# Token stage of a fused token-mix, attention and MLP kernel: the copies of x move to the end of ScalarE's turn, one turn ahead of their use

## The chip, the cores and the metric

The kernel runs on one core of a Trainium2 chip. Its time is the device time of one execution in microseconds (us). For the kernel before it is the median of three runs. The profile is that of one further execution. The engines are named as in the profile: PE is TensorE, DVE is VectorE, ACT is ScalarE, POOL is GpSimd, SP is SyncE, which here only issues DMAs.

## The reference, cut to what matters

32 samples are computed. Only the token part and the beginning of the attention part concern the change; the rest (solving the landmark systems, the output of the attention, the gated MLP) comes in later phases that the change leaves alone.

```python
# token part, for each sample: x is (64 channels, 256 tokens, 4 heads)
q, k, v = proj(Wq), proj(Wk), proj(Wv)           # 64 -> 64 channels, for each head
ew = exp(w_bias * mask); ek = exp(k)
y = sigmoid(q) * (ew @ (ek * v)) / (ew @ ek)
h = layernorm(y @ out_w + out_b + flatten(x)) * ln_g + ln_b      # (256 tokens, 256)
# the 128 text tokens are appended: 384 tokens
xn = layernorm(concat(h, txt))
Q, K, V = xn @ Wq.T + bq, xn @ Wk.T + bk, xn @ Wv.T + bv         # 16 heads of 16
C_Q, C_K = squared distances of Q and K to the landmarks (rows of K)
Phi_Q, Phi_K = exp(-C_Q / temperature), exp(-C_K / temperature)
W = Phi_K[landmarks] + REG * I;  Z = Phi_K.T @ V and the sums of Phi_K
```

## The kernel before, in words

`systems_phase` (L426) is the token stage. It is written for a number of landmark slots; with these inputs the version with 16 slots runs, in which CH is 2. Each engine has a program of its own, and each of these is a call of `pipeline` (L85): a list of steps, each with a skew, gone through once in a turn. In turn t a step with skew s works on sample t - s. The first `peel` turns and the last `peel - 2` ones are written out, and those between are a hardware loop over pairs of turns. Steps stand in the order in which the engine executes them, and engines meet through semaphores alone: `ready[stage]` counts the matmul jobs of a stage that are done, `free[stage]` counts how often its PSUM bank has been emptied, and a wait names the sample whose count it wants (`back=2` is the sample two before). PSUM has eight banks; five of them go round among the jobs in the order of the list `order` (L477), and `Ring.wait` (L121) works out from the skews whose emptying a job has to await.

TensorE's turn is `order`: the k and v projections of x (kv, L574 and L577), q (L589, L591), the two mixes den and num (L605), the distances cq, the turned kernels t (L686), the transpose xt of the normed tokens (L636, L638), the product z (L699), the projections ak and aq (L402), the token output h with the residual (L615, L619, L624), the projection v (L402) and the distances ck (L674, L675).

Matmuls are done in fp32r, in which an fp32 value is carried as a rounded part and a remainder. For x this is made as follows. SP loads x twice, into both halves of the partitions of X (`load_x`, L519, two DMAs of 256 KB), and X has two buffers. ScalarE's `split_x` (L714) writes XS, which is X rounded and turned from token-major to head-major (L718, all 128 partitions, read in steps of four elements), and XO, the same thing for the first 64 partitions (L720, read again from X; the two partitions behind them hold ones for the biases). VectorE's `low_x` (L943) then replaces the upper 64 partitions of XS by the remainder, X - XS (L945). XS and XO have two buffers each, and are read on TensorE by kv, q and h. So `split_x` waits for h of the sample two before, and `load_x` for both readers of X, through `xs_low` and `xo_made`.

ScalarE's turn after that: the exponentials of k and q (L728, L734), the second norm (`norm2`, L750), the kernels of K (`kernels_k`, L788), `split_x`, the first norm (`norm1`, L742), the rounded part of the transposed tokens (`take_xt`, L758), the kernels of Q (L796), then three passes for each of K and Q (`take`, L774 to L777). VectorE's: ek * v (L866), the end of the inverse square root (L386 to L392), the clamps of ck (L977), the denominator (L875), the clamps of cq, the copies of the turned kernels (`take_turned`, L986), the remainder of the transposed tokens (`low_xt`, L925), the reciprocals (`inverse`, L882), y (L890), `low_x`, statistics of h and txt (L900), the remainder of K (`low`, L938), the product and sum for z (`right_sides`, L997 to L1008), the remainder of Q, the additions to v (L953), statistics (L908) and the start of the inverse square root. POOL does the affine part of the first norm (L815, L820), the systems (L826, L830), the remainders of the squares (L841) and the landmarks' operands (L851). SP's turn is: load txt, store z, load x, store h, store the systems, store PQ.

The lists of steps with their skews, which set all this:

```python
pipeline(sy, [(2, load_txt), (6, store_z), (0, load_x), (3, store_h), (5, store_w), (5, store_pq)], peel=8)
pipeline(act, [(1, exp_k), (1, exp_q), (3, norm2), (4, kernels_k), (0, split_x), (2, norm1),
               (3, take_xt), (4, kernels_q), (3, take("ak")), (3, take("aq"))], peel=6)
```

Of the kernel before, what the change touches and what calls it, by code (L numbers as in the profile page):

```python
# [7 lines left out]
ACT = mybir.ActivationFunctionType  # L8
# [8 lines left out]
C, L, HT = 64, 256, 4  # L17
M = C * HT
NT = 3
# [65 lines left out]
def pipeline(eng, stages, peel=4):  # L85

    def turn(t, pair, u):  # L90
        for skew, step, *more in stages:
            if isinstance(t, int) and not 0 <= t - skew < N + sum(more):
                continue
            step(Sample(t - skew, pair + (u - skew) // 2, (u - skew) % 2))

    for t in range(peel):
        turn(t, t // 2, t % 2)
    with eng.Fori(peel // 2, N // 2) as pair:
        for u in range(2):
            turn(pair * 2 + u, pair, u)  # L100
    for t in range(N, N + peel - 2):
        turn(t, t // 2, t % 2)
# [323 lines left out]
def systems_phase(nc, ins, t, slots, spill):  # L426
# [4 lines left out]
    CH = HA // hpc  # L431
    CPO = CH // 2
    TL = T + slots
    TB = max(1, CH * P // 512)
    TW = CH * P // TB
    ZB = 1 if slots == SMALL else 2
# [3 lines left out]
    with ExitStack() as ctx, nc.Block() as block:  # L440
# [3 lines left out]
        def sem(name):  # L444
# [29 lines left out]
        Z = sb("z", [P, 2, CH, R])  # L474
        W = sb("w", [P, 2, CH, slots])

        order = ([("kv", 0, 1), ("kv", 1, 1), ("q", 0, 1), ("den", 0, 1), ("num", 0, 1)]  # L477
                 + [("cq", i, 4) for i in range(CH)] + [("t", i, 4) for i in range(NT * TB)]
                 + [("xt", 0, 3), ("xt", 1, 3)] + [("z", i, 4) for i in range(ZB)]
                 + [("ak", 0, 3), ("ak", 1, 3), ("aq", 0, 3), ("aq", 1, 3), ("h", 0, 1)]  # L480
                 + [("v", i, 3) for i in range(NT)] + [("ck", i, 3) for i in range(CH)])
        per = {stage: sum(1 for job in order if job[0] == stage) for stage, _, _ in order}
        ready = {s: Signal(sem("ready_" + s), n) for s, n in per.items()}
        free = {s: Signal(sem("free_" + s), n) for s, n in per.items()}
# [33 lines left out]
        def _(sy):  # L518
            def load_x(x):  # L519
                if x.follows(2):  # L520
                    sy.wait_ge(xs_low.sem, xs_low.upto(x, back=2))
                if x.follows(2):
                    sy.wait_ge(xo_made.sem, xo_made.upto(x, back=2))
                for half in (slice(0, C), slice(C, P)):
                    sy.dma_start(X[half, x.par, :, :].rearrange("p l h -> p (l h)"),
                                 ins["x"][bass.ds(x.s, 1)].rearrange("n c l -> c (n l)")).then_inc(x_loaded[x.par], 16)
# [25 lines left out]
            def store_z(x):  # L552
# [3 lines left out]
                    .then_inc(z_stored[x.par], 16)  # L556


            pipeline(sy, [(2, load_txt), (6, store_z), (0, load_x), (3, store_h), (5, store_w), (5, store_pq)],
                     peel=8)  # L560
            for stored in (h_stored, pq_stored, z_stored, w_stored):
                for i in range(2):
                    sy.wait_ge(stored[i], 16 * N // 2)
# [2 lines left out]
        def _(pe):  # L566
# [140 lines left out]
                       "den": lambda i: mix("den", 0), "num": lambda i: mix("num", 1)}  # L707
            step_of |= {s: (lambda i, s=s: project(s, i)) for s in ("ak", "aq")}
            step_of |= {s: (lambda i, s=s: distance(s, i)) for s in ("ck", "cq")}
            pipeline(pe, [(skew, step_of[stage](i)) for stage, i, skew in order], peel=6)  # L710

        @block.scalar
        def _(act):
            def split_x(x):  # L714
                act.wait_ge(x_loaded[x.par], 2 * dma_count(x))
                if x.follows(2):
                    act.wait_ge(ready["h"].sem, ready["h"].upto(x, back=2))
                act.activation(XS[:, x.par, :, :], X[:, x.par, :, :].rearrange("p l h -> p h l"), ACT.Copy)\  # L718
                    .then_inc(xs_high.sem, 1)
                act.activation(XO[0:C, x.par, :, :], X[0:C, x.par, :, :].rearrange("p l h -> p h l"), ACT.Copy)\  # L720
                    .then_inc(xo_made.sem, 1)

            def exp_k(x):
                for i in range(2):
# [72 lines left out]
                        .then_inc(pq_made.sem, 1)  # L797

            if CH == 2:
                pipeline(act, [(1, exp_k), (1, exp_q), (3, norm2), (4, kernels_k), (0, split_x), (2, norm1),  # L800
                               (3, take_xt), (4, kernels_q), (3, take("ak")), (3, take("aq"))], peel=6)
            else:
                pipeline(act, [(1, exp_k), (1, exp_q), (3, norm2), (0, split_x), (2, norm1), (4, kernels_q),
                               (3, take_xt), (3, take("ak")), (3, take("aq")), (3, kernels_k)], peel=6)

        @block.gpsimd
        def _(po):
# [46 lines left out]
                            a["bd_2"][:, i % CPO, :].rearrange("p (h k) -> p h k", h=hpc), ALU.mult)\  # L854
                            .then_inc(ll_made.sem, 1)

            pipeline(po, [(2, affine), (4, system), (3, low_square("ak")), (3, landmarks), (3, low_square("aq"))], peel=6)

        @block.vector
        def _(ve):  # L860
# [18 lines left out]
            def inverse(i):  # L879
                def step(x):  # L880
                    ve.wait_ge(free["den"].sem, free["den"].upto(x))
                    ve.reciprocal(DE[:, i, :], DE[:, i, :]).then_inc(de_made.sem, 1)  # L882
                return step
# [105 lines left out]
            def right_sides(x):  # L989
# [18 lines left out]
                    ve.tensor_scalar(own, own, t.reg[:, 1:2], None, ALU.mult).then_inc(z_made.sem, 1)  # L1008


            after, at_once = ([(4, clamp("ck"))], []) if CH == 2 else ([], [(3, clamp("ck"))])
            pipeline(ve, [(1, v_exp_k(0)), (1, v_exp_k(1)), (2, stats(2), 1)] + after + [
                (1, denominator), (4, clamp("cq")), (4, take_turned), (3, low_xt), (1, inverse(0)),
                (1, inverse(1)), (1, y), (0, low_x), (1, stats_before, 1), (3, low("ak")), (4, right_sides),
                (3, low("aq")), (3, take_v(0)), (3, take_v(1)), (3, take_v(2)),
                (1, stats(0), 1), (1, stats(1), 1)] + at_once, peel=6)


def solve_phase(nc, ins, t, slots, spill):
# [694 lines left out]
```

## Time and profile before

| | us |
|---|---|
| median of three runs | 1880.97 (1880.52 to 1880.98) |
| the profiled execution | 1878.32 |
| its span in the profile | 1876.70 |
| token stage in the trace, about | 24 to 880 |
| TensorE busy over the span | 1638.8 |
| VectorE busy | 1411.1 |
| ScalarE busy | 830.8 |
| POOL busy | 428.5 |

The span goes from the first to the last instruction in the trace of one execution. A row of a timeline gives the start, the time, the engine, the line and operation, output and inputs with their shapes, how many instructions the row merges, and in brackets how long the engine was idle ahead of it and what released it. The time of a merged row is that of all of its instructions together, with what they overlap counted once. Matmuls overlap, and their ends are modelled, so an idle time shown for TensorE can be some tenths shorter than the delay. A row of waits gives the engine and line that waited, what released it, the total, how many times, and the longest.

### The profile page before, as it was taken

Reading aid. Unit: us, or ns where it says so; the run is one execution under the profiler, and the core shown is the slowest. Engines: PE = TensorE matmul, PEld = TensorE weight load, DVE = VectorE, ACT = ScalarE, POOL = GpSimd, SP = SyncE. Lnnn points to the kernel's source line nnn. Section 1 sums busy time; section 2 is a strip of 40 time slices with the busy share of each in tenths; the row PEclk is TensorE's granted clock in tenths of the full one; section 3 lists DMA queues with packets and bytes.
Section 4 is the critical chain, followed back from the end, with each engine's and each line's share of the span. In section 5 each row is a group of like instructions: output and inputs, shape, how many; then the busy total and the mean of one; then the engine's idle time right before and its main releaser. Section 6 shows DMA issues by size and latency. Waiting matters only on the chain. (4 is left out here: it accounts for less than half of the span.)

```text
span 1876.7 us, 37062 instructions
## 1 busy us (share of the span) xinstructions
PE 1638.8 (87%) x11116; PEld 1585.7 (84%) x11116; DVE 1411.1 (75%) x4275; ACT 830.8 (44%) x1582; POOL 428.5 (23%) x532
## 2 busy tenths in 40 slices
PE   2899999999999999995007999999999999999997
PEld 2788888888888888885007999999999999999997
DVE  3788778888778888775975777777777777777773
ACT  3467666667666667643102333333333333333322
POOL 1243333443334443332310100110011011001100
PEclk9999999999999999998558999999999999999998
DMA  3122211121211122112010110111011111101110
GB/s 91 43 64 65 63 46 53 59 63 63 63 46 52 60 63 63 50 40 93 19 55 9 52 53 26 51 51 51 26 51 51 35 42 51 51 26 51 51 34 19
DMA packets 72824, 93.47 MB, mean 50 GB/s; under 512 B 31647, under 2 KB 51169, under 8 KB 72513
## 3 DMA queue, kind: packets, MB, share of 16 engines
q1 hardware_dynamic: 71184, 91.05, 16.1%
q10 hardware_dynamic: 1584, 1.77, 0.3%
q8 instruction: 24, 0.39, 0.1%
q14 instruction: 32, 0.25, 0.0%
HBM read 53.41 MB, written 39.39 MB: 49 GB/s over the span
## 5 line engine op out<-in xcount | busy, mean ns | idle before, releaser
L402 PE MATMUL bank<-w,b_hid 128*128 128x284 f32 x2304 | 334.3, 299 | 7.3 <-DVE b_hid L1479 7.0
L402 PEld LDWEIGHTS bank<-w,b_hid 128*128 128x128 f32 x2304 | 311.8, 189 | 15.0 <-DVE b_hid L1479 12.9
L402 PE MATMUL bank<-b_xt,w 128*128 128x384 f32 x1536 | 317.3, 342 | 0.0
L402 PEld LDWEIGHTS bank<-b_xt,w 128*128 128x128 f32 x1536 | 267.9, 189 | 0.0
L1402 ACT ACTIVATE b_hid<-bank 128x384 fp32r<-128x384 f32 x256 | 126.0, 492 | 258.2 <-PE bank L1337 258.2
L1436 POOL TENSOR_TENSOR b_yy<-b_yl,bz 128x272 f32<-128x272 f32 x32 | 23.2, 726 | 683.9 <-DMA b_yl<-y_spill 683.9
L1479 DVE SCALAR_TENSOR_TENSOR b_hid<-bank,b_hid 128x384 fp32r<-128x384 f32 x256 | 132.5, 550 | 18.9 <-ACT b_hid L1402 18.4
L1278 PE MATMUL bank<-b_yy,b_pq 128*128 128x136 f32 x384 | 52.6, 289 | 101.2 <-DMA b_pq<-pq_spill 101.2
L1278 PEld LDWEIGHTS bank<-b_yy,b_pq 128*128 128x128 f32 x384 | 49.9, 199 | 101.4 <-DMA b_pq<-pq_spill 101.4
L815 POOL TENSOR_TENSOR a_h<-a_h,a_ln_g 128x256 f32<-128x256 f32 x64 | 45.4, 733 | 391.3 <-ACT a_h L742 391.3
L841 POOL TENSOR_TENSOR a_ks<-a_kw,a_ks 128x400 fp32r<-128x400 f32 x64 | 102.0, 1593 | 82.7 <-ACT a_ks L777 82.7
L728 ACT ACTIVATE a_ek<-bank 128x256 f32<-128x256 f32 x64 | 24.6, 385 | 215.4 <-PE bank L577 215.4
L977 DVE TENSOR_SCALAR a_ck<-bank,a_ln 128x384 f32<-128x384 f32 (+1 forms) x128 | 80.1, 626 | 51.4 <-PE bank L675 45.7
L605 PE MATMUL bank<-a_ew,a_ek 128*128 128x256 f32 x512 | 117.4, 383 | 0.0
L402 PEld LDWEIGHTS bank<-a_attn_wv,a_xt 128*128 128x128 f32 x576 | 70.0, 188 | 47.6 <-DVE a_zm L997 47.5
L402 PE MATMUL bank<-a_attn_wv,a_xt 128*128 128x256 f32 x576 | 76.7, 287 | 35.6 <-DVE a_zm L997 35.6
L882 DVE RECIPROCAL a_de<-a_de 128x256 f32<-128x256 f32 x64 | 107.3, 1719 | 0.1
L605 PEld LDWEIGHTS bank<-a_ew,a_ek 128*128 128x128 f32 x512 | 96.2, 192 | 12.2
L402 PE MATMUL bank<-a_xt,a_attn_wk 128*128 128x400 f32 x384 | 79.2, 355 | 24.9 <-DVE a_xt L925 24.9
L1498 DVE TENSOR_TENSOR b_xt<-bank,b_xt 128x384 fp32r<-128x384 f32 x64 | 32.7, 552 | 85.1 <-ACT b_xf L1395 85.1
L402 PEld LDWEIGHTS bank<-a_xt,a_attn_wk 128*128 128x128 f32 x384 | 68.4, 190 | 30.8 <-DVE a_xt L925 30.7
L1420 ACT ACTIVATE b_e<-b_d 128x9 f32<-128x9 f32 x64 | 13.2, 206 | 171.1 <-DVE b_d L1538 161.7
(219 smaller groups left out, 4033.9 us busy)
## 6 DMA issues: line engine op xcount, KB each, us to landing
a_x<-in_x SPq DMA_DIRECT2D x64, 256.0 KB, 4.2
h_spill<-a_h SPq DMA_DIRECT2D x32, 384.0 KB, 2.4
pq_spill<-a_pq SPq DMA_DIRECT2D x32, 384.0 KB, 2.4
b_pq<-pq_spill SPq DMA_DIRECT2D x32, 384.0 KB, 3.2
b_h<-h_spill SPq DMA_DIRECT2D x32, 384.0 KB, 3.7
out<-b_out SPq DMA_DIRECT2D x32, 384.0 KB, 2.6
a_h<-in_txt SPq DMA_DIRECT2D x32, 128.0 KB, 2.0
s_w<-in_w SPq DMA_DIRECT2D x1, 1136.0 KB, 9.0
```

Source lines behind the costliest of these rows:

```text
L402: mm = pe.matmul(out, a, b, start=start and n == 0, stop=stop and n == len(passes) - 1)
L605: mm = pe.matmul(ring.bank(stage)[:, hp * L:(hp + 1) * L], EK[:, x.par, sc, which, hp * P:(hp + 1) * P], ew[:, sc, :], start=(sc == 0), st ...
L728: act.activation(EK[:, x.par, i, 0, :], ring.bank("kv", i)[:, 0:M], ACT.Exp).then_inc(ek_made.sem, 1)
L815: po.tensor_tensor(H[:, x.par, i, :], H0[:, i, :], ln_g[:, :], ALU.mult).then_inc(hg_made.sem, 1)
L841: po.tensor_tensor(square[:, 1, i, :], whole[:, i, :], square[:, 0, i, :], ALU.subtract)\
L882: ve.reciprocal(DE[:, i, :], DE[:, i, :]).then_inc(de_made.sem, 1)
L977: ve.tensor_scalar(CK[:, i % 2, 0:width], ring.bank(stage, i)[:, 0:width], LN[:, i:i + 1], 0.0, ALU.subtract, ALU.max).then_inc(free[stage ...
L1278: mm = pe.matmul(ring.bank("o", i)[:, c * hpc * R:(c + 1) * hpc * R], PQ[:, x.par, c, i * P:(i + 1) * P], YY[:, x.par, c, :, :].rearrange( ...
L1402: act.activation(HID[:, x.par, 0, i, :], ring.bank("hid", i)[:, 0:T], ACT.Relu)\
L1436: po.tensor_tensor(YY[:, x.par, :, :, :], YL[:, x.par, :, :].unsqueeze(2).broadcast_to([P, CH, hpc, R]), t.bz[:, :, :].unsqueeze(1).broadc ...
L1479: ve.scalar_tensor_tensor(out=HID[:, x.par, 1, i, :], in0=ring.bank("hid", i)[:, 0:T], scalar=0.0, in1=HID[:, x.par, 0, i, :], op0=ALU.max ...
L1498: ve.tensor_tensor(XT[:, x.par, 1, i, :], ring.bank("xt", i)[:, 0:T], XT[:, x.par, 0, i, :], ALU.subtract).then_inc(free["xt"].sem, 1)
```

## The change

Three things are changed in the token stage. All steps but `load_x` and `split_x` get one more turn of skew, on every engine, `low_x` among them; `peel` rises by two, from 6 to 8 and for SP from 8 to 10. `split_x` goes from the middle of ScalarE's turn to its end (with 16 slots; with 64 it stands ahead of the last step). And XO is read from the lower half of XS, packed, instead of from X in steps of four elements, behind a wait for XS; `load_x` loses its wait for XO.

```diff
--- before.py
+++ after.py
@@ -474,11 +474,11 @@
         Z = sb("z", [P, 2, CH, R])
         W = sb("w", [P, 2, CH, slots])
 
-        order = ([("kv", 0, 1), ("kv", 1, 1), ("q", 0, 1), ("den", 0, 1), ("num", 0, 1)]
-                 + [("cq", i, 4) for i in range(CH)] + [("t", i, 4) for i in range(NT * TB)]
-                 + [("xt", 0, 3), ("xt", 1, 3)] + [("z", i, 4) for i in range(ZB)]
-                 + [("ak", 0, 3), ("ak", 1, 3), ("aq", 0, 3), ("aq", 1, 3), ("h", 0, 1)]
-                 + [("v", i, 3) for i in range(NT)] + [("ck", i, 3) for i in range(CH)])
+        order = ([("kv", 0, 2), ("kv", 1, 2), ("q", 0, 2), ("den", 0, 2), ("num", 0, 2)]
+                 + [("cq", i, 5) for i in range(CH)] + [("t", i, 5) for i in range(NT * TB)]
+                 + [("xt", 0, 4), ("xt", 1, 4)] + [("z", i, 5) for i in range(ZB)]
+                 + [("ak", 0, 4), ("ak", 1, 4), ("aq", 0, 4), ("aq", 1, 4), ("h", 0, 2)]
+                 + [("v", i, 4) for i in range(NT)] + [("ck", i, 4) for i in range(CH)])
         per = {stage: sum(1 for job in order if job[0] == stage) for stage, _, _ in order}
         ready = {s: Signal(sem("ready_" + s), n) for s, n in per.items()}
         free = {s: Signal(sem("free_" + s), n) for s, n in per.items()}
@@ -519,8 +519,6 @@
             def load_x(x):
                 if x.follows(2):
                     sy.wait_ge(xs_low.sem, xs_low.upto(x, back=2))
-                if x.follows(2):
-                    sy.wait_ge(xo_made.sem, xo_made.upto(x, back=2))
                 for half in (slice(0, C), slice(C, P)):
                     sy.dma_start(X[half, x.par, :, :].rearrange("p l h -> p (l h)"),
                                  ins["x"][bass.ds(x.s, 1)].rearrange("n c l -> c (n l)")).then_inc(x_loaded[x.par], 16)
@@ -556,8 +554,8 @@
                     .then_inc(z_stored[x.par], 16)
 
 
-            pipeline(sy, [(2, load_txt), (6, store_z), (0, load_x), (3, store_h), (5, store_w), (5, store_pq)],
-                     peel=8)
+            pipeline(sy, [(3, load_txt), (7, store_z), (0, load_x), (4, store_h), (6, store_w), (6, store_pq)],
+                     peel=10)
             for stored in (h_stored, pq_stored, z_stored, w_stored):
                 for i in range(2):
                     sy.wait_ge(stored[i], 16 * N // 2)
@@ -707,7 +705,7 @@
                        "den": lambda i: mix("den", 0), "num": lambda i: mix("num", 1)}
             step_of |= {s: (lambda i, s=s: project(s, i)) for s in ("ak", "aq")}
             step_of |= {s: (lambda i, s=s: distance(s, i)) for s in ("ck", "cq")}
-            pipeline(pe, [(skew, step_of[stage](i)) for stage, i, skew in order], peel=6)
+            pipeline(pe, [(skew, step_of[stage](i)) for stage, i, skew in order], peel=8)
 
         @block.scalar
         def _(act):
@@ -717,8 +715,8 @@
                     act.wait_ge(ready["h"].sem, ready["h"].upto(x, back=2))
                 act.activation(XS[:, x.par, :, :], X[:, x.par, :, :].rearrange("p l h -> p h l"), ACT.Copy)\
                     .then_inc(xs_high.sem, 1)
-                act.activation(XO[0:C, x.par, :, :], X[0:C, x.par, :, :].rearrange("p l h -> p h l"), ACT.Copy)\
-                    .then_inc(xo_made.sem, 1)
+                act.wait_ge(xs_high.sem, xs_high.upto(x))
+                act.activation(XO[0:C, x.par, :, :], XS[0:C, x.par, :, :], ACT.Copy).then_inc(xo_made.sem, 1)
 
             def exp_k(x):
                 for i in range(2):
@@ -797,11 +795,11 @@
                         .then_inc(pq_made.sem, 1)
 
             if CH == 2:
-                pipeline(act, [(1, exp_k), (1, exp_q), (3, norm2), (4, kernels_k), (0, split_x), (2, norm1),
-                               (3, take_xt), (4, kernels_q), (3, take("ak")), (3, take("aq"))], peel=6)
+                pipeline(act, [(2, exp_k), (2, exp_q), (4, norm2), (5, kernels_k), (3, norm1), (4, take_xt),
+                               (5, kernels_q), (4, take("ak")), (4, take("aq")), (0, split_x)], peel=8)
             else:
-                pipeline(act, [(1, exp_k), (1, exp_q), (3, norm2), (0, split_x), (2, norm1), (4, kernels_q),
-                               (3, take_xt), (3, take("ak")), (3, take("aq")), (3, kernels_k)], peel=6)
+                pipeline(act, [(2, exp_k), (2, exp_q), (4, norm2), (3, norm1), (5, kernels_q), (4, take_xt),
+                               (4, take("ak")), (4, take("aq")), (0, split_x), (4, kernels_k)], peel=8)
 
         @block.gpsimd
         def _(po):
@@ -854,7 +852,7 @@
                             a["bd_2"][:, i % CPO, :].rearrange("p (h k) -> p h k", h=hpc), ALU.mult)\
                             .then_inc(ll_made.sem, 1)
 
-            pipeline(po, [(2, affine), (4, system), (3, low_square("ak")), (3, landmarks), (3, low_square("aq"))], peel=6)
+            pipeline(po, [(3, affine), (5, system), (4, low_square("ak")), (4, landmarks), (4, low_square("aq"))], peel=8)
 
         @block.vector
         def _(ve):
@@ -1008,12 +1006,12 @@
                     ve.tensor_scalar(own, own, t.reg[:, 1:2], None, ALU.mult).then_inc(z_made.sem, 1)
 
 
-            after, at_once = ([(4, clamp("ck"))], []) if CH == 2 else ([], [(3, clamp("ck"))])
-            pipeline(ve, [(1, v_exp_k(0)), (1, v_exp_k(1)), (2, stats(2), 1)] + after + [
-                (1, denominator), (4, clamp("cq")), (4, take_turned), (3, low_xt), (1, inverse(0)),
-                (1, inverse(1)), (1, y), (0, low_x), (1, stats_before, 1), (3, low("ak")), (4, right_sides),
-                (3, low("aq")), (3, take_v(0)), (3, take_v(1)), (3, take_v(2)),
-                (1, stats(0), 1), (1, stats(1), 1)] + at_once, peel=6)
+            after, at_once = ([(5, clamp("ck"))], []) if CH == 2 else ([], [(4, clamp("ck"))])
+            pipeline(ve, [(2, v_exp_k(0)), (2, v_exp_k(1)), (3, stats(2), 1)] + after + [
+                (2, denominator), (5, clamp("cq")), (5, take_turned), (4, low_xt), (2, inverse(0)),
+                (2, inverse(1)), (2, y), (1, low_x), (2, stats_before, 1), (4, low("ak")), (5, right_sides),
+                (4, low("aq")), (4, take_v(0)), (4, take_v(1)), (4, take_v(2)),
+                (2, stats(0), 1), (2, stats(1), 1)] + at_once, peel=8)
 
 
 def solve_phase(nc, ins, t, slots, spill):
```

## Rows read from the trace of the kernel before

**Rows 1.** The page: busy time of the engines, and one DMA issue with its landing.

```profile
PE 1638.8 (87%) x11116; PEld 1585.7 (84%) x11116; DVE 1411.1 (75%) x4275; ACT 830.8 (44%) x1582; POOL 428.5 (23%) x532
...
a_x<-in_x SPq DMA_DIRECT2D x64, 256.0 KB, 4.2
```

**Rows 2.** Waits from 200 to 800 us: total, times, longest.

```profile
DVE a_xt L925 <- ACT a_xt L758: 49.8, 24, 2.4
...
PE bank L402 <- DVE a_zm L997: 27.7, 23, 1.2
...
PE bank L402 <- DVE a_xt L925: 19.0, 24, 1.2
```

**Rows 3.** Timeline of a steady turn, TensorE: second transpose, then V.

```profile
508.77 0.83 PE L638 MATMUL bank<-gather,a_xn 128*128 128x128 f32 x6
...
520.67 2.39 PE L402 MATMUL bank<-a_attn_wv,a_xt 128*128 128x256 f32 x18 [1.20 <-DVE a_zm L997]
```

**Rows 4.** Timeline of the same turn, ScalarE.

```profile
501.77 0.60 ACT L734 ACTIVATE a_eq<-bank 128x512 f32<-128x512 f32 x1 [0.63 <-PE bank L591]
...
505.59 2.05 ACT L718 ACTIVATE a_xs<-a_x 128x1024 fp32r<-128x1024 f32 x1
507.55 2.07 ACT L720 ACTIVATE a_xo<-a_x 64x1024 fp32r<-64x1024 f32 x1
...
510.41 0.89 ACT L758 ACTIVATE a_xt<-bank 128x400 fp32r<-128x400 f32 x2
...
518.78 0.66 ACT L777 ACTIVATE a_qs<-bank,a_attn_bq 128x384 fp32r<-128x384 f32 x1
525.76 0.39 ACT L728 ACTIVATE a_ek<-bank 128x256 f32<-128x256 f32 x1 [6.32 <-PE bank L577]
```

**Rows 5.** Timeline of the same turn, VectorE.

```profile
511.92 3.35 DVE L882 RECIPROCAL a_de<-a_de 128x256 f32<-128x256 f32 x2
...
516.02 2.06 DVE L945 TENSOR_TENSOR a_xs<-a_x,a_xs 64x1024 fp32r<-64x1024 f32 x1
...
520.19 0.43 DVE L997 TENSOR_TENSOR a_zm<-bank,bz 128x272 f32<-128x272 f32 x1
```

**Rows 6.** Timelines of the turn after the last copy of x, all engines.

```profile
802.45 2.39 PE L402 MATMUL bank<-a_attn_wv,a_xt 128*128 128x256 f32 x18 [1.21 <-DVE a_zm L997]
...
816.45 0.83 PE L638 MATMUL bank<-gather,a_xn 128*128 128x128 f32 x6
...
825.54 2.48 PE L402 MATMUL bank<-a_attn_wv,a_xt 128*128 128x256 f32 x18
...
816.86 0.57 DVE L925 TENSOR_TENSOR a_xt<-bank,a_xt 128x400 fp32r<-128x400 f32 x1 [0.58 <-ACT a_xt L758]
...
818.35 3.35 DVE L882 RECIPROCAL a_de<-a_de 128x256 f32<-128x256 f32 x2
...
822.27 0.62 ACT L777 ACTIVATE a_ks<-bank,a_attn_bk 128x400 fp32r<-128x400 f32 x1
...
822.97 1.05 POOL L841 TENSOR_TENSOR a_ks<-a_kw,a_ks 128x400 fp32r<-128x400 f32 x1 [0.40 <-ACT a_ks L777]
```

**Rows 7.** Timeline, VectorE: first and last of the 28 products z before that turn.

```profile
110.32 0.43 DVE L997 TENSOR_TENSOR a_zm<-bank,bz 128x272 f32<-128x272 f32 x1
...
801.96 0.43 DVE L997 TENSOR_TENSOR a_zm<-bank,bz 128x272 f32<-128x272 f32 x1
```

**Rows 8.** Timelines of the first turns, TensorE, ScalarE, VectorE.

```profile
49.08 1.99 PE L624 MATMUL bank<-a_ow,a_yt 128*128 128x256 f32 x8 [2.09 <-DVE a_yt L890]
...
72.15 0.83 PE L638 MATMUL bank<-gather,a_xn 128*128 128x128 f32 x6
...
52.27 0.38 ACT L728 ACTIVATE a_ek<-bank 128x256 f32<-128x256 f32 x1 [6.95 <-PE bank L577]
...
76.89 3.35 DVE L882 RECIPROCAL a_de<-a_de 128x256 f32<-128x256 f32 x2
```

**Rows 9.** Timeline of the steady turn, POOL: second remainder of K's squares.

```profile
516.69 2.25 POOL L841 TENSOR_TENSOR a_ks<-a_kw,a_ks 128x400 fp32r<-128x400 f32 x1 [0.40 <-ACT a_ks L777]
```

## The prediction

> **What bounds the kernel now.** The page comes first: TensorE is busy for 87% of the span [rows 1], and the token stage, which the change touches, is the first 880 us. Busy shares do not say what a turn waits for, so the table of waits inside the steady part is next (24 turns, 200 to 800 us) [rows 2]. TensorE stops in two places: before the K projection, released by VectorE's low part of the turned tokens (L925), 19.0 us in 24 turns, and before the V projection, released by VectorE's product z (L997), 27.7 us in 23. VectorE itself stops before L925 for ScalarE's copy L758, 49.8 us in 24 turns, 2.1 a turn. ScalarE stops mostly before its first exponential.
>
> The timelines of one turn [rows 3 to 5] show how the three stops hang together. I measure from the start of V on TensorE, 520.67. TensorE ends the second transpose of a turn at 508.77 + 0.83 = 509.60. ScalarE starts L758 for both only at 510.41, because the two copies of x (L718 from 505.59, L720 from 507.55) and the norm lie ahead of it. VectorE's reciprocals start at 511.92, 2.32 after the transpose's end, and then VectorE runs without a stop through y, the low part of x, the statistics and K's low part to z at 520.19: 8.27 us. V starts 0.48 later. So the bound is a loop: V, TensorE's work to the second transpose, ScalarE's L758, VectorE's chain to z, V.
>
> The turn after the last x has been copied shows the same path without the copies [rows 6]: V at 802.45, the second transpose ends at 816.45 + 0.83 = 817.28 (14.83 later), VectorE sat idle 0.58 before the first L925 and starts its reciprocals at 818.35, 1.07 after the transpose. TensorE is ready for the next V at 825.54, 23.09 us after the last one, and goes straight on.
>
> **The change, part by part.**
> 1. The copies of x leave the place ahead of L758. A steady turn becomes 14.83 + 1.07 + 8.27 + 0.48 = 24.65 us. The stop before K goes, since TensorE now gets its release as it ends z. The stop before V stays, 24.65 - 23.09 = 1.56 us: VectorE's chain is late next, and it keeps the low part of x (2.06). The product z runs once in each of the turns between 110.32 and 801.96, 27 intervals in 691.64 us, mean 25.62 [rows 7]. At 24.65 they take 665.6. **Term: -26.1 us.**
> 2. The first turn with a transpose, still filling the pipe: 72.15 + 0.83 = 72.98 is its end and the reciprocals start at 76.89 [rows 8], 3.91 against 1.07: -2.8. From there to the first z, at 110.32, is 33.43 us. V has no z to wait for in this turn, so it becomes one turn of 23.09 from reciprocals to reciprocals, plus 8.27: 31.36. That is -2.1.
> 3. The copies now stand at the end of ScalarE's turn and wait for the residual product h of two samples back. In old terms this is h of the turn that ends, where it was one turn older. In a steady turn ScalarE is through at 518.78 + 0.66 = 519.44 [rows 4], and h ends about there too (TensorE is ready for V 1.56 before it starts, 519.1). The first copy takes 2.05. The second now reads packed words: ScalarE's 512 packed elements took 0.60, the 1024 strided ones 2.07 [rows 4]. Bounds 0.6 and 2.07; I take twice the first less its fixed part, 1.05, plus 0.1 for the added wait on the first copy, behind which nothing but that copy is queued. So they end near 519.4 + 3.2 = 522.6. The first exponential starts at 525.76: 3.1 us of cover, down from 6.32 idle. With 2.07 the cover is still 2.1. Cost in steady turns: nothing. If the cover fails, the denominators on TensorE wait one for one.
> 4. In the first two turns that cover is missing, as V and the distances do not lie between h and the next exponential. h of the first turn ends at 49.08 + 1.99 = 51.07, the copies would end at 54.3, and the exponential ran at 52.27 [rows 8]: 2.0 us late. About 1 us of it reaches TensorE, because it has matmuls of q left. The next turn likewise, 1 to 1.4. Against that, the norm now follows at once, where h waited for it. Bounds for both together: 0 and 3; I take +0.6, near the low end, because VectorE's row of reciprocals and not the exponential set the end of these turns.
> 5. The load of x loses its wait on the second copy, but the wait for x's low part, which stays, now falls near the end of the turn before. Behind it on the SP queue are the stores of h, of the systems and of PQ, about 5 us later than now, and the load of txt. Every buffer of these is double and read two turns on; the load of x lands in 4.2 us [rows 1] and is wanted 20 us after. Cost nothing; without the cover, ScalarE would wait for what the landing is late.
> 6. The norm and POOL's affine pair come about 4 us earlier: they are waited for by the statistics, a later point, at no gain. Low part of x and all else only move a turn in name; the waits between TensorE, VectorE and POOL keep their distances. One more turn of fill holds only a load and a copy, which now runs while it waited for data before. Four more turns are written out instead of looped. Written-out turns (the last ones) keep the loop's spacing; I cost them at nothing, bounds -1 and +2.
>
> Sum: -26.1 - 2.8 - 2.1 + 0.6 = -30.4 us. On the profiled execution, 1876.70 of span in 1878.32, that gives 1846.3 and 1847.9; the median of the runs, 1880.97, lies 2.65 above, so 1850.6.
>
> The Trainium skill (ScalarE: Activation LUTs, What ACT_TABLE_LOAD costs) gives an ACTIVATE without pointer operands 186 ns and 0.833 ns an element, 1.04 us at 1024. The packed row agrees (0.61 against 0.60) and the strided one does not (2.07). By the page alone the two copies would end at 521.5, and the sum would be the same.
>
> **Rivals.**
> A. *Low part of x and POOL trade places.* POOL's second square of K ran from 516.69 for 2.25 us while VectorE's low part of x held 516.02 to 518.08 [rows 5, 9], and takes 1.05 without it [rows 6]. ScalarE delivers that square at 822.27 + 0.62 = 822.89, 5.61 after the transpose; VectorE would reach the low part of x 1.07 + 4.10 = 5.17 after it. The margin shrinks from 0.6 to 0.4 us. If POOL came first, VectorE's chain would grow by 1.05: a turn of 25.70, 27 of them +2.2, less the head 4.3: 1878.9, no change. Against it: the order still favours VectorE. By the Trainium skill (SBUF — State Buffer, Who interferes with whom) a VectorE instruction with two SBUF inputs and a POOL instruction that reads SBUF exclude each other for the whole instruction, the first to issue winning; the POOL row of 2.25 agrees.
> B. *VectorE is late at L925.* Its spare time there is 0.58 [rows 6]. Every 0.1 us a turn that its other work grows beside the moved copies costs 2.7 us past that. With half of the gain of part 1 lost: 1850.6 + 13 = 1864.
> C. *The chain shrinks too*, down to TensorE's own 23.09: 27 x 1.56 = 42 more, 1808. Nothing in the rows shortens the 8.27.
> D. *It doesn't do what it says*: L925 waits for something besides the copies, so the stop stays. 1881. Against it, rows 6.
> E. *Slower.* The copies at the end of ScalarE's turn hold up the first exponential. The point is 6.3 us for the pair from h's end, where 3.2 is worked out and the strided pair now takes about 4.0. At twice that, 8.3 us, the exponential is 2 late, some 1.5 reach TensorE, a turn is 26.15: 27 x 0.53 = +14, less 2 at the head, 1893. For it: it does happen in the first two turns.
>
> **How the numbers follow.** Forecast 0.81, A 0.04, B 0.08, C 0.02, D 0.02, E 0.03. The range takes part 4 and part 6 at both ends (about 3 either way), a possible 2 us more where the slow matmuls of the first turns recover, and most of B: 1844 to 1862. A measurement of this kernel can tell 0.2%, 3.8 us, from no change. Faster: forecast, B and C with the cases between, 0.92; same: A, D and a share of B, 0.05; slower: E, 0.03.
>
> **What the changed profile would show.** Spacing of z 24.6 to 24.7 us in every turn, where it alternated; no TensorE stop before K, still about 1.2 us shown before V; VectorE's idle before L925 0.5 to 0.6; L720 near 1.0 us; ScalarE idle before the first exponential near 3 us; the exponentials of the second and third samples late by 1 to 2 us. Wrong would be: a spacing above 25 us, ScalarE's L758 starting later than 0.1 after the transpose's end, a new stop of TensorE at the denominators, or a low part of x over 2.5 us.

## The result, and the profile after

The changed kernel takes 1851.83 us (median of 4 runs, 1848.53 to 1853.82) beside 1880.74 us for the kernel before on the same chip (4 runs, the three above and one more); the ratio is 0.9842, interval [0.9827, 0.9856]. The profiled execution took 1848.53 us with a span of 1846.6; 1847.9 and 1846.3 were forecast. In the changed kernel the lines behind the load of x stand two lower: L923 is the old L925, L995 the old L997, L716 and L719 are the two copies.

Waits of the changed kernel, 200 to 800 us, as in [rows 2]:

```profile
ACT a_ek L726 <- PE bank L575: 89.0, 48, 6.4
...
PE bank L402 <- DVE a_zm L995: 28.9, 24, 1.2
DVE a_xt L923 <- ACT a_xt L756: 24.0, 48, 0.7
```

TensorE's stop before K is gone from the list. The stop before V is as it was, and VectorE's idle time at the low part of x^T is down from 49.8 to 24.0 (two short waits a turn where it was one long one).

A steady turn of the changed kernel, the timelines of TensorE, ScalarE, VectorE and POOL:

```profile
516.93 0.83 PE L636 MATMUL bank<-gather,a_xn 128*128 128x128 f32 x6
...
527.59 2.39 PE L402 MATMUL bank<-a_attn_wv,a_xt 128*128 128x256 f32 x18 [1.21 <-DVE a_zm L995]
...
525.69 0.66 ACT L775 ACTIVATE a_qs<-bank,a_attn_bq 128x384 fp32r<-128x384 f32 x1
526.48 2.05 ACT L716 ACTIVATE a_xs<-a_x 128x1024 fp32r<-128x1024 f32 x1
528.57 1.06 ACT L719 ACTIVATE a_xo<-a_xs 64x1024 fp32r<-64x1024 f32 x1
532.68 0.39 ACT L726 ACTIVATE a_ek<-bank 128x256 f32<-128x256 f32 x1 [3.06 <-PE bank L575]
...
518.83 3.36 DVE L880 RECIPROCAL a_de<-a_de 128x256 f32<-128x256 f32 x2
522.22 0.69 DVE L888 TENSOR_TENSOR a_yt<-a_de,bank 128x512 f32<-128x512 f32 x1
522.94 2.06 DVE L943 TENSOR_TENSOR a_xs<-a_x,a_xs 64x1024 fp32r<-64x1024 f32 x1
...
527.11 0.43 DVE L995 TENSOR_TENSOR a_zm<-bank,bz 128x272 f32<-128x272 f32 x1
...
523.60 2.25 POOL L839 TENSOR_TENSOR a_ks<-a_kw,a_ks 128x400 fp32r<-128x400 f32 x1 [0.40 <-ACT a_ks L775]
```

The second transpose ends at 516.93 + 0.83 = 517.76, and the reciprocals start 1.07 later, where it was 2.32 before [rows 3, 5]. From there to z it is 8.28 (8.27 before), then 0.48 to V. Both copies fit between the end of ScalarE's turn and the exponential, with 3.06 us to spare. POOL's second square still comes behind VectorE's low part of x.

The products z, VectorE's timeline: the first; the 28th; the last one of the stage.

```profile
107.77 0.43 DVE L995 TENSOR_TENSOR a_zm<-bank,bz 128x272 f32<-128x272 f32 x1
...
773.79 0.43 DVE L995 TENSOR_TENSOR a_zm<-bank,bz 128x272 f32<-128x272 f32 x1
...
846.70 0.44 DVE L995 TENSOR_TENSOR a_zm<-bank,bz 128x272 f32<-128x272 f32 x1 [1.75 <-PE bank L697]
```

The account against [rows 7]: the first z is 2.55 us earlier; 27 intervals take 666.02 us, 24.67 each, where they took 691.64: -25.62. The last z of the kernel before:

```profile
877.70 0.44 DVE L997 TENSOR_TENSOR a_zm<-bank,bz 128x272 f32<-128x272 f32 x1 [1.75 <-PE bank L699]
```

So 31.00 are gained up to there, and 2.83 of them in the four intervals after the 28th. The next stage gives back 0.9: the spans differ by 30.1.

Those 2.8 us stand almost wholly behind one stop of TensorE, after which its clock differed. TensorE's timeline at the end of the stage, the changed kernel:

```profile
805.10 0.77 PE L402 MATMUL bank<-a_qt,a_ll 128*128 128x384 f32 x3 [3.40 <-DVE a_ck L975]
805.70 0.34 PE L672 MATMUL bank<-a_qs,a_bd 128*128 128x384 f32 x1
```

The same stop in the kernel before:

```profile
833.21 1.30 PE L402 MATMUL bank<-a_qt,a_ll 128*128 128x384 f32 x3 [3.38 <-DVE a_ck L977]
834.31 0.52 PE L674 MATMUL bank<-a_qs,a_bd 128*128 128x384 f32 x1
```

TensorE had stood still for the same time, and afterwards ran at 2.4 GHz in one trace (granted clock 1.00 from 805 to 808 us) and at 1.2 GHz in the other (0.50 from 833 to 836). In the interval that holds this stop z came after 19.80 us instead of 22.55. A stretch whose granted clock lies between 0.50 and 1.00 holds both levels.

### The profile page after: what moved, and what is told of

Same layout as the page of the kernel before. It is cut to its first block and busy times, and to the rows that moved or that the text cites. A ratio compares the mean times of both kernels' runs of the same rounds, so it can differ in the third digit from the quotient of the medians.

```text
span 1846.6 us, 36917 instructions
## 1 busy us (share of the span) xinstructions
PE 1631.2 (88%) x11116; PEld 1583.4 (86%) x11116; DVE 1418.6 (77%) x4275; ACT 810.9 (44%) x1582; POOL 428.0 (23%) x532
## 5 line engine op out<-in xcount | busy, mean ns | idle before, releaser
L1335 PE MATMUL bank<-b_zt,lora_b 96*128 96x384 f32 x256 | 86.5, 338 | 0.1
L402 PE MATMUL bank<-wo,b_ot 128*128 128x256 f32 x576 | 80.5, 286 | 1.2 <-DVE b_ot L1487 1.2
```

What stands on the lines that cost most here:

```text
L402: mm = pe.matmul(out, a, b, start=start and n == 0, stop=stop and n == len(passes) - 1)
L1335: pe.matmul(ring.bank("hid", i)[:, 0:T], lo_b[:, own], ZT[0][:, :], start=False, stop=True)\
```

## The experiments

In all tables and texts here a turn is the distance from one product z to the next in the steady part.

**1. The packed copy alone.** The kernel before, with the second copy of x taken from the first:

```diff
-                act.activation(XO[0:C, x.par, :, :], X[0:C, x.par, :, :].rearrange("p l h -> p h l"), ACT.Copy)\
-                    .then_inc(xo_made.sem, 1)
+                act.wait_ge(xs_high.sem, xs_high.upto(x))
+                act.activation(XO[0:C, x.par, :, :], XS[0:C, x.par, :, :], ACT.Copy).then_inc(xo_made.sem, 1)
```

> The kernel before, with one part of the change: the second copy of x is read packed from the first, behind a wait for it; order and skews as before. Theory (the loss is the copies' time ahead of L758): the pair takes 3.0 us where it took 4.0, L758 starts 0.95 us earlier but not before the transposes are done, so the turns of 25.91 and 25.37 become 24.96 and 24.66, mean 24.8; 27 of them give -22 us, the head another -1 to -2: 1857. Rival (the gain is that of the place at the end of the turn alone): no change, 1881.

Measured: 1855.36 us, ratio 0.9873 [0.9857, 0.9888]. Waits, 200 to 800 us:

```profile
PE bank L402 <- DVE a_zm L997: 28.8, 24, 1.2
DVE a_xt L925 <- ACT a_xt L758: 27.8, 25, 1.5
```

Z products, VectorE's timeline:

```profile
506.57 0.43 DVE L997 TENSOR_TENSOR a_zm<-bank,bz 128x272 f32<-128x272 f32 x1
...
531.23 0.43 DVE L997 TENSOR_TENSOR a_zm<-bank,bz 128x272 f32<-128x272 f32 x1
...
556.27 0.43 DVE L997 TENSOR_TENSOR a_zm<-bank,bz 128x272 f32<-128x272 f32 x1
```

With the copies still in mid-turn, 1 us less of them brings the turn to 24.66 and 25.04 in alternation, 24.83 in the mean. By the medians this one edit gives 1.27% where the whole change gives 1.58%.

**2. Place and skew alone.** The changed kernel with the second copy by stride from X again, and the load of x waiting for it again (on the changed kernel):

```diff
+                if x.follows(2):
+                    sy.wait_ge(xo_made.sem, xo_made.upto(x, back=2))
...
-                act.wait_ge(xs_high.sem, xs_high.upto(x))
-                act.activation(XO[0:C, x.par, :, :], XS[0:C, x.par, :, :], ACT.Copy).then_inc(xo_made.sem, 1)
+                act.activation(XO[0:C, x.par, :, :], X[0:C, x.par, :, :].rearrange("p l h -> p h l"), ACT.Copy)\
+                    .then_inc(xo_made.sem, 1)
```

> The changed kernel, but the second copy is read again from X in steps of four (and the load of x waits for it again). Theory: the copies end 1.0 us later where 3.1 us of cover lie ahead of the first exponential, so steady turns stay at 24.67 us; only the second and third turns, without cover, lose about 1 us each: 1853 to 1854. Rival (the packed copy carries part of the gain): turns of 25 or more, 1865 or more.

Measured: 1850.81 us, ratio 0.9843 [0.9829, 0.9856]: as the whole change. ScalarE's timeline:

```profile
506.41 2.08 ACT L718 ACTIVATE a_xs<-a_x 128x1024 fp32r<-128x1024 f32 x1
508.40 2.07 ACT L720 ACTIVATE a_xo<-a_x 64x1024 fp32r<-64x1024 f32 x1
512.69 0.38 ACT L728 ACTIVATE a_ek<-bank 128x256 f32<-128x256 f32 x1 [2.22 <-PE bank L577]
```

The strided copy still takes 2.07, and 2.2 us of cover are left; the turn is 24.67. So the two halves of the change do not add up: 1.27% and 1.57% apart, 1.58% together. Each takes copies off the way to L925, the packed form in every second turn down to the same 24.67 and the place in every turn; there VectorE's chain to z ends last.

In the first turns the strided form has no cover either. The profiled execution (1854.03 us, the longest of the five) has its first z at 112.46, 4.7 us later than the changed kernel, but its TensorE also ran at 1.2 GHz from 54 to 60 us (granted clock 0.50, 1.00 in the changed kernel). How much of the 4.7 is the copy's was not separated; the medians of the two kernels do not differ.

**3. The place without the skew.** The kernel before with the copies at the end of ScalarE's turn, for the x of that same turn:

```diff
-                pipeline(act, [(1, exp_k), (1, exp_q), (3, norm2), (4, kernels_k), (0, split_x), (2, norm1),
-                               (3, take_xt), (4, kernels_q), (3, take("ak")), (3, take("aq"))], peel=6)
+                pipeline(act, [(1, exp_k), (1, exp_q), (3, norm2), (4, kernels_k), (2, norm1),
+                               (3, take_xt), (4, kernels_q), (3, take("ak")), (3, take("aq")), (0, split_x)], peel=6)
```

> The kernel before with the copies of x at the end of ScalarE's turn but without the additional turn of skew (second copy from X). Theory: VectorE's low part of x now waits for a copy made at the end of the same turn, 10.6 us after the transposes instead of 5.2, and V starts 4.2 + 0.5 us behind that: a turn of about 30.1 us, 27 of them +121: about 2000. Rival (the place alone is what counts, the skew is only bookkeeping): 1852.

Measured: 2055.55 us, ratio 1.0934 [1.0918, 1.0951]. TensorE's and VectorE's timelines:

```profile
501.89 4.21 PE L402 MATMUL bank<-a_attn_wv,a_xt 128*128 128x256 f32 x18 [6.45 <-DVE a_zm L997]
...
529.06 1.96 DVE L945 TENSOR_TENSOR a_xs<-a_x,a_xs 64x1024 fp32r<-64x1024 f32 x1 [5.37 <-ACT a_xs L718]
```

VectorE waits 5.4 us in the middle of its chain for the copy, and TensorE 6.45 us for z. Without the skew this place makes a turn 6.3 us longer than the kernel before. The turn is some 31.9 us, nearly 2 more than the expectation: V takes 3.8 to 4.2 us here, 2.39 behind the short stop in the kernel before and the changed one. Behind the 6.45 us stop TensorE runs at 1.2 GHz for a while (granted clock 0.60 from 502 to 507 us, 1.00 from 507 to 530). The skew with the copies in their old place was not tried. By the code that is a circle: the copies would wait in mid-turn for an h that TensorE issues later in the same turn, behind projections that need x^T, and ScalarE takes x^T behind the copies.

**4. How much cover there is.** The changed kernel with the first copy made three times over, each after the one before (+4.2 us ahead of the exponential). The x it computes with is the same.

```diff
-        xs_high = Signal(sem("xs_high"), 1)
+        xs_high = Signal(sem("xs_high"), 3)
...
-                act.activation(XS[:, x.par, :, :], X[:, x.par, :, :].rearrange("p l h -> p h l"), ACT.Copy)\
-                    .then_inc(xs_high.sem, 1)
+                for n in range(3):
+                    if n:
+                        act.wait_ge(xs_high.sem, xs_high.upto(x, n - 1))
+                    act.activation(XS[:, x.par, :, :], X[:, x.par, :, :].rearrange("p l h -> p h l"), ACT.Copy)\
+                        .then_inc(xs_high.sem, 1)
```

> The changed kernel with the first copy of x made three times, 4.2 us more at the end of ScalarE's turn. Theory (3.1 us of cover, and 0.4 between the exponentials' end and their use on TensorE): the exponentials come 1.1 us late and TensorE loses about 0.7 a turn, 24.67 becomes 25.4: +20 us, and the first turns lose about 8 more: 1880. Rival one (no cover): all 4.2 us are paid, 29 us a turn, 1970. Rival two (ScalarE never on the path): 1852.

Measured: 1871.61 us, ratio 0.9955 [0.9939, 0.997]. ScalarE's timeline:

```profile
498.71 6.28 ACT L719 ACTIVATE a_xs<-a_x 128x1024 fp32r<-128x1024 f32 x3
505.02 1.06 ACT L722 ACTIVATE a_xo<-a_xs 64x1024 fp32r<-64x1024 f32 x1
505.99 0.63 ACT L729 ACTIVATE a_ek<-bank 128x256 f32<-128x256 f32 x2
```

The exponential comes 6.2 us after the start of V, 5.1 to 5.2 in the changed kernel. The steady turn grows by 0.1 only: the exponential itself has about 1 us to spare, where my forecast counted 0.4. Nearly all of the cost, 20 us, is at the head (first z at 127.61 instead of 107.77), where I expected 8. The trace shows most of it. The copies of two samples stand ahead of the first exponential, which starts at 46.30 instead of 37.39, 8.9 later. For the exponentials of the second and third samples TensorE stops 4.83 and 4.85 us instead of 0.39 and 0.43, another 8.9. About 2 us remain, which were not divided; the granted clock was 0.66 from 80 to 90 us, 1.00 in the changed kernel.

**5. What holds the turn at 24.67?** If it is VectorE's chain, then taking its low part of x (2.06 us) out from between V and z must shorten the turn. Two places for it, on the changed kernel; the second stands behind the take of V:

```diff
-                (2, inverse(1)), (2, y), (1, low_x), (2, stats_before, 1), (4, low("ak")), (5, right_sides),
+                (2, inverse(1)), (2, y), (2, stats_before, 1), (4, low("ak")), (5, right_sides), (1, low_x),
```
```diff
-                (2, inverse(1)), (2, y), (1, low_x), (2, stats_before, 1), (4, low("ak")), (5, right_sides),
-                (4, low("aq")), (4, take_v(0)), (4, take_v(1)), (4, take_v(2)),
+                (2, inverse(1)), (2, y), (2, stats_before, 1), (4, low("ak")), (5, right_sides),
+                (4, low("aq")), (4, take_v(0)), (1, low_x), (4, take_v(1)), (4, take_v(2)),
```

> The changed kernel with one move on VectorE: the subtraction that takes x's low part (2.06 us) stands behind the step that writes the right sides, so it no longer stands between TensorE's V and z products. My theory: with both copies cheap or moved, VectorE's chain from V to z (8.27 us) sets the 24.67 us turn; 2.06 us shorter, the turn falls until something else ends last. TensorE's own work with no stop is 23.1 us, but the exponential's products come late and should stop it for 0.6 to 1.0 us, so a turn of some 24.0 us: 27 turns by 0.65 us are 17 us less, 1835 us. Rival: the chain through ScalarE (exponential and copies) ends together with it, so the turn stays at 24.6 to 24.7 us: 1849 to 1853 us.

> The changed kernel with VectorE's subtraction for x's low part (2.06 us) moved to the end of its turn, behind the take of V. My theory: as for the move behind the right sides, VectorE's chain from V to z is 2.06 us shorter, and a turn takes some 24.0 us: 1835 us; there may be a stop of TensorE at the products on the low part instead. Rival: low part late for TensorE's projections, which wait for it: no gain, 1850 us or more.

Measured: 1840.99 us, ratio 0.98 [0.9784, 0.9817], a turn of 24.29; and 1833.23 us, ratio 0.9752 [0.9736, 0.9768], a turn of 23.98 and 24.41 in alternation. The second is the fastest kernel of the study. Its timelines, TensorE and POOL:

```profile
504.24 1.99 PE L603 MATMUL bank<-a_ew,a_ek 128*128 128x256 f32 x8 [0.38 <-DVE a_ek L864]
...
518.91 2.48 PE L402 MATMUL bank<-a_attn_wv,a_xt 128*128 128x256 f32 x18
...
523.49 0.32 PE L572 MATMUL bank<-a_wkv_hi,a_xs 128*128 128x128 f32 x1 [0.29 <-DVE a_xs L943]
...
516.48 1.04 POOL L839 TENSOR_TENSOR a_ks<-a_kw,a_ks 128x400 fp32r<-128x400 f32 x1 [0.40 <-ACT a_ks L775]
```

V follows without a stop, so the bound of 24.67 was the chain to z. The chain and ScalarE's work did not end together: the rival's 1849 to 1853 is out. What is left are stops of 0.3 us at the low part of x itself, in every turn, and 0.4 at the exponential's product, in every second. That is 0.5 of the 1.1 us by which a turn of 24.2 is longer than TensorE's 23.09; the rest was not traced. In the first of the two kernels TensorE stops 0.9 us a turn in front of K's distances instead, released by VectorE's low part of the Q side, which there stands behind the moved subtraction. Its waits, 200 to 750 us:

```profile
PE bank L402 <- DVE a_qt L936: 19.7, 23, 0.9
```

**6. Is the old place harmless once the second copy is packed?** The two moves of experiment 5 on the kernel before, with the packed copy of experiment 1; then the changed order with the strided copy of experiment 2, and the kernel before with nothing but the subtraction moved. The edit to the old order, first to behind the right sides (e8), then to behind the take of V (e9, e11); e10 has the second edit of experiment 5:

```diff
-                (1, inverse(1)), (1, y), (0, low_x), (1, stats_before, 1), (3, low("ak")), (4, right_sides),
+                (1, inverse(1)), (1, y), (1, stats_before, 1), (3, low("ak")), (4, right_sides), (0, low_x),
```
```diff
-                (1, inverse(1)), (1, y), (0, low_x), (1, stats_before, 1), (3, low("ak")), (4, right_sides),
-                (3, low("aq")), (3, take_v(0)), (3, take_v(1)), (3, take_v(2)),
+                (1, inverse(1)), (1, y), (1, stats_before, 1), (3, low("ak")), (4, right_sides),
+                (3, low("aq")), (3, take_v(0)), (0, low_x), (3, take_v(1)), (3, take_v(2)),
```

> The kernel before, in its old order and with its old skew, with two edits: the second copy of x from the first, packed (as in e1_packed_only), and VectorE's subtraction for x's low part behind the step that writes the right sides. My theory: the old place of the copies costs nothing beyond 0.2 us a turn once the second is packed, so this kernel is near the changed one with the same move: 24.1 to 24.3 us a turn, 1838 to 1845 us. Rival: the low part is needed early in the old order, where the copies come in mid-turn, and the move costs what it gives: 24.8 us a turn, 1855 us as e1_packed_only.

> The kernel before, in its old place and skew, with the packed second copy and VectorE's subtraction for x's low part behind the take of V (the place it has in e7_lowx_last). My theory: with the subtraction ahead of the low part of A.Q, TensorE stopped 0.84 us a turn there, which this removes; what is left is the 3.1 us of copies ahead of ScalarE's h and x^T, which hold VectorE up by 1.4 to 2.0 us at the low part of x^T. So a turn of 24.2 to 24.5 us, 1840 to 1848 us: the place of the copies is worth 7 to 15 us once VectorE's chain is out of the way. Rival 1: the place is worth nothing, 1833 us as e7_lowx_last. Rival 2: the late x^T sets the turn alone, 1857 us as e8.

> The changed kernel with the second copy of x taken from X again, by stride (as in e2_place_only), and VectorE's subtraction for x's low part behind the take of V. My theory: in the new place the 1 us of the strided form is covered even in the shorter turn, where ScalarE is idle 2.1 to 2.2 us ahead of the first exponential: 1833 to 1836 us. Rival: the cover is used up, each turn is longer by some 0.3 to 1.0 us: 1841 us or more.

> The kernel before with one move alone: VectorE's subtraction for x's low part behind the take of V; both copies in mid-turn, the second by stride. My theory: with 4.1 us of copies ahead of h and x^T the late low part of x^T ends last, so that the subtraction's 2.06 us are worth little: 1865 to 1879 us. Rival: VectorE's chain to z is the bound of the kernel before: 2.06 us a turn less, 1825 to 1840 us.

| low part of x stands | copies in mid-turn, second strided | mid-turn, second packed | end of turn, second strided | end of turn, second packed |
|---|---|---|---|---|
| ahead of z | 1 (the kernel before) | 0.9873 | 0.9843 | 0.9842 (the change) |
| behind the right sides | | 0.9874 [0.9855, 0.9892] | | 0.9800 |
| behind the take of V | 1.0118 [1.0098, 1.0138] | 0.9952 [0.9931, 0.9973] | 0.9796 [0.9772, 0.982] | 0.9752 |

The table's figures are ratios to the kernel before; the intervals of the others stand with their experiments. My theory on the old place was wrong three times. With the subtraction behind the right sides I expected 1838 to 1845 us and got 1856.99, as the rival had it; with it last 1840 to 1848 and got 1870.66, slower than without the move; and with strided copies as well, 1865 to 1879 against 1901.09. For the new place the median of 1839.11 lies between the 1833 to 1836 expected and the rival's 1841; the turns decide it, 23.98 and 24.41, the same as with the packed copy, where the rival wanted 0.3 us more or longer. The traces say why the old place loses. Old place, packed, subtraction last; the waits from 200 to 750 us:

```profile
DVE a_xt L925 <- ACT a_xt L758: 51.1, 22, 2.4
...
ACT a_xn L750 <- DVE a_rs L392: 41.3, 21, 2.3
...
PE bank L402 <- DVE a_xt L925: 22.8, 22, 1.1
```

And ScalarE's timeline:

```profile
526.85 1.59 ACT L750 ACTIVATE a_xn<-a_h,a_rs 128x256 f32<-128x256 f32 x3 [1.72 <-DVE a_rs L392]
...
529.38 2.08 ACT L718 ACTIVATE a_xs<-a_x 128x1024 fp32r<-128x1024 f32 x1
531.49 1.06 ACT L721 ACTIVATE a_xo<-a_xs 64x1024 fp32r<-64x1024 f32 x1
532.45 1.00 ACT L742 ACTIVATE a_h<-bank,a_rs 128x256 f32<-128x256 f32 x2
533.35 0.88 ACT L758 ACTIVATE a_xt<-bank 128x400 fp32r<-128x400 f32 x2
```

The subtraction, now behind V, delays VectorE's arithmetic for the norm; ScalarE waits 1.7 to 2.3 us for it ahead of the second norm (L750), where it waited 0.4 in experiment 1 (9.9 us in 24 turns); and between that norm and x^T (L758) stand the 3.1 us of copies, or 4.1 strided. TensorE is stopped 1.0 to 1.1 us a turn before K, and 1.9 with the strided copy (39.4 us in 21 turns). In the new place ScalarE waits as long for the norm (45.3 us in 23 turns), but nothing stands behind it that TensorE's K is waiting for, and the stop before K does not appear.

So with the subtraction where it was, the two halves of the change were two ways toward the same 24.67 us. With it last, the place is worth 37.4 us with the packed copy (1870.66 - 1833.23) and 62.0 with the strided one (1901.09 - 1839.11), the packed form 30.4 in the old place and, by the medians, 5.9 in the new. For the 5.9 the two intervals just do not meet (they were taken on different chips), and no trace shows where it would lie: the turns are equal and the first z comes at 107.53 and 107.35. The packed kernel's profiled execution was the longest of its four (1837.35 us), so the traces are nearer to each other than the medians are.

## Why the prediction was right, and where it was not

It gave 1850.6 us, and 1851.83 was measured, inside the range. By its own steps:

1. **Steady turns.** 24.65 us a turn forecast, 24.67 measured; over 27 turns -26.1 forecast, -25.62 measured. The loop (V, second transpose, L758, VectorE's chain, V) was read rightly from the turn without copies [rows 6], and experiments 3 and 5 show it from both sides: a wait put into the chain sets the turn, and 2.06 us taken out of it shorten it.
2. **The first turns.** The reciprocals start 1.07 after the second transpose in the first turn with one, as forecast (-2.8). From there to z it is 107.77 - 75.59 = 32.18 instead of 31.36: -1.25, where -2.1 was forecast. The reason stands below the list.
3. **The copies hidden.** Packed copy 1.05 forecast, 1.06 measured; idle time before the exponential 3.1 forecast, 3.03 to 3.14 measured. Experiment 2 shows the second half of it: in the steady turns the cover holds at 2.07 too. The prediction did not see what experiment 1 shows, that the packed form by itself carries four fifths of the gain. It wrote the whole term to the place, which does reach all of it alone (experiment 2); a sum of terms cannot show that the packed form alone would have come close.
4. **The head.** +0.6 forecast, +1.54 measured (the second transpose ends at 74.52 instead of 72.98 [rows 8]), inside its bounds of 0 and 3. The exponentials of the second and third samples start at 54.40 and 68.13 instead of 52.27 and 65.34, late by 2.1 and 2.8 where 1 to 2 stood in the text. TensorE stops 0.39 and 0.43 us for them, and ran at a lower clock ahead of the first: granted clock 0.68 from 50 to 54 us, 1.00 in the kernel before, and the last matmuls of the first h took 2.97 us instead of 1.99. So part of the 1.54 may be the clock's and not the copies'. With part 2 the head gives 2.55 instead of 4.3: the term that was mis-sized.
5. **Load and stores.** Nothing, as forecast: x lands in 3.7 us in place of 4.2, and no wait on a load stands in the table of waits.
6. **Everything else.** Forecast at nothing between -1 and +2; the last turns gave 2.8 us and the next stage took back 0.9. This is the clock behind one stop, which in this pair of traces fell the right way. It is no property of the change: the kernel of experiment 2, with the same order, ran at 1.2 GHz behind the same stop (0.50, 3.38 us idle) and has the changed kernel's median within the interval.

The step in part 2 that was mis-sized is the first turn with a transpose. The prediction took TensorE's own 23.09 for it, and it was 23.96 (the next reciprocals start at 99.55). With no z to wait for, TensorE ends V before the landmarks' operands for K's distances are there (`ll_made`, made by POOL behind VectorE's low part of K). TensorE's and POOL's timelines:

```profile
82.79 2.48 PE L402 MATMUL bank<-a_attn_wv,a_xt 128*128 128x256 f32 x18
85.79 0.78 PE L402 MATMUL bank<-a_kt,a_ll 128*128 128x400 f32 x3 [0.53 <-issue]
...
83.97 1.72 POOL L849 TENSOR_TENSOR a_ll<-a_kt,a_bd 128x128 fp32r<-128x128 f32 x4 [1.42 <-DVE a_kt L936]
```

The distances start 0.10 after POOL is done (83.97 + 1.72 = 85.69) and 3.00 after V, where they came 2.22 behind the V at 802.45 in the kernel before. The profile names no releaser for this stop; that it is POOL's is read from the times and the wait in the code. With the subtraction last (experiment 6, new place, strided copy) the stop is gone and the same turn takes 23.19.

The errors, +0.5, +1.75 and -1.9, nearly cancel in the span; that the sum came out within 0.3 us of it is luck. Of the rivals, A and E did not come: POOL's second square stays 0.66 us behind VectorE's low part, and the copies have room. B and D did not come either: VectorE is idle 0.5 us at L923, as the 0.58 of [rows 6] had it, and the stop before K is gone. Rival E's point was put too early by a microsecond, and its price was put in the wrong place: experiment 4 made the pair 7.3 us long instead of 3.1, and the steady turns lost 0.1, the head 20. Rival C was dismissed with "nothing in the rows shortens the 8.27", rightly for this change; experiment 5 shows that an order of VectorE's list does, and that the new place of the copies is what allows it (1833.23 us with it, 1870.66 without).

## What to carry to other kernels

Find the turn in which the suspect does not occur (here the first after the last copy) and read the distances there: it gives the new bound and what ends last next, and it was right to 0.02 us a turn. When two edits of one change relieve the same wait, time each alone before giving the gain to one; then move what bounds next, since only that shows which of the two has room left. A step moved off one engine's path to another's costs what stands behind it there, so follow the queue behind the step and not only the step: the same subtraction, moved the same way, gained some 17 us with the copies at the end of the turn (ratio 0.9752 for 0.9842) and lost some 15 with them in the middle (0.9952 for 0.9873).

## What the runs showed of the hardware

- ScalarE's copy of 1024 elements takes 2.0 to 2.1 us when it reads every fourth word (the copies from X, by turning "l h" into "h l"), and 1.06 when it reads packed words. The strided form takes this long on 64 partitions and on 128; the packed one was seen on 64. The Trainium skill (SBUF — State Buffer, Door 1: The DMA port swizzle) has lines of 16 bytes in SBUF, with a penalty for each access that crosses to a new one. Four words are 16 bytes, so the trace agrees as far as it goes; it doesn't say which level of the memory makes the difference.
- VectorE's low part of x takes 2.06 us beside a POOL instruction of one 400-column square, which then takes 2.25 instead of 1.04 to 1.06. Moved behind V it stands beside POOL's pair of 384-column squares and takes 2.70 itself. The Trainium skill (SBUF — State Buffer, Who interferes with whom) says that a VectorE instruction with two SBUF inputs and a POOL instruction that reads SBUF contend; both rows agree with it.
- Behind idle times of TensorE that are equal within 0.1 us the granted clock is sometimes full and sometimes half: 3.40 us and 1.00 in the changed kernel, 3.38 and 0.50 in the kernel before and in experiment 2, 3.38 and 0.65 in experiment 4, over the 3 us behind the stop. One such stop is worth up to 2.8 us here, more than several terms of the sum. Why the level differs was not found.
